# Two attention layers on one core: where the weighing stands among the second layer's scores

## The edit

The scores of the next step are issued one head at a time: those of head 0 ahead of the weighing of this step, those of head 1 behind it and ahead of the unit. The waits on the copied queries and keys are taken with head 0 alone. All else stays.

```diff
-                def scores(mb, s, last_pair=None):
+                def scores(mb, s, heads):
                     u, t = s // NT, s % NT
                     it, ss = mb * PAIRS + PAIRS + u, mb * S + S + s
-                    if t == 0:
+                    if t == 0 and 0 in heads:
                         pe.wait_ge(q_in, (it + 1) * COPIES)
                         pe.wait_ge(k0_in, (it + 1) * COPIES)
-                    if t == NT // 2:
+                    if t == NT // 2 and 0 in heads:
                         pe.wait_ge(k1_in, (it + 1) * COPIES)
-                    for j in range(2):
+                    for j in heads:
...
                 def step(kind, mb, s):
-                    if not (kind == "last" and s == S - 1):
-                        scores(mb, s + 1)
+                    ahead = not (kind == "last" and s == S - 1)
+                    if ahead:
+                        scores(mb, s + 1, (0,))
                     weigh(mb, s)
+                    if ahead:
+                        scores(mb, s + 1, (1,))
                     for unit in units(kind, s):
...
-                scores(-1, 0)
+                scores(-1, 0, (0, 1))
```

## What the kernel has to compute

```python
q = _conv1x1(x, Wq, bq).reshape(b, HEAD, dh, h, w) + PE      # dh = 32
k = _conv1x1(x, Wk, bk).reshape(b, HEAD, dh, h, w) + PE
v = _conv1x1(x, Wv, bv).reshape(b, HEAD, ch, h, w)           # ch = 64
...
qk = jnp.einsum('bhnd,bhdm->bhnm', q, k) * scale
qk = jax.nn.softmax(qk, axis=2)                              # over n, the queries
out = jnp.einsum('bhnm,bhmc->bhnc', qk, v)
out = out.transpose(0, 1, 3, 2).reshape(b, c, h, w)
out = _conv1x1(_mish(_conv1x1(out, W1, b1)), W2, b2) + x
```

## Where the time went without the edit

| | |
|---|---|
| time, median of 3 runs | 4001.27 us (3990.59 to 4004.5) |
| the profiled execution | 3992.95 us, span 3991.2 us |
| layer 1, first to last scores | 2454.5 to 3916.4 us of the span |
| PE busy | 3709.4 us, 93% |
| DVE busy | 2353.8 us, 59% |
| ACT busy | 1974.0 us, 49% |
| POOL busy | 1804.8 us, 45% |
| idle of PE before layer 1's scores, ended by ACT's exponential | 21.1 us, 46 times |
| idle of PE before layer 1's weighing, ended by DVE's `vs` | 4.2 us, 8 times |
| mean granted clock of TensorE | 0.969 |

### Its profile

The page is one execution under the profiler, slowest core; times in us unless marked ns, Lnnn a source line. Parts: engine busy times, 40 slices in busy tenths (PEclk is TensorE's granted clock), DMA queues, the critical chain, the costliest instruction groups (busy, mean ns, idle before and its releaser), DMA issues. The chain is left out here.

```text
span 3991.2 us, 49570 instructions
## 1 busy us (share of the span) xinstructions
PE 3709.4 (93%) x14816; PEld 2150.8 (54%) x14816; DVE 2353.8 (59%) x2860; ACT 1974.0 (49%) x2799; POOL 1804.8 (45%) x951
## 2 busy tenths in 40 slices
PE   4889999999999999999999865899999999999997
PEld 3556555556456456455555323455555555555554
DVE  4455564664654655554644522677777676868675
ACT  1244444344354444444454442556656575757564
POOL 0356576576576675675776762012122131303030
PEclk7999999999999999999999987999999999999998
DMA  6244434444353443445353104336353544546352
GB/s 209 82 143 139 151 92 146 140 115 141 114 150 123 128 148 105 130 144 153 96 156 112 41 22 127 87 86 206 98 181 115 166 128 148 170 121 201 96 160 77
DMA packets 241686, 513.63 MB, mean 129 GB/s; under 512 B 45008, under 2 KB 50768, under 8 KB 239344
## 3 DMA queue, kind: packets, MB, share of 16 engines
q1 hardware_dynamic: 239344, 509.51, 42.4%
q10 hardware_dynamic: 2048, 0.53, 0.1%
HBM read 326.65 MB, written 115.34 MB: 111 GB/s over the span
## 5 line engine op out<-in xcount | busy, mean ns | idle before, releaser
L1293 POOL TENSOR_TENSOR zacc<-zacc,prob 128x1024 f32<-128x1024 f32 x448 | 1088.2, 2434 | 456.6 <-ACT prob L835 456.5
L1129 DVE TENSOR_REDUCE nmax<-ps_s 128x1 f32<-128x1024 f32 x512 | 626.4, 1223 | 755.0 <-PE ps_s L654 753.1
L835 ACT ACTIVATE prob<-ps_t 128x1024 f32<-128x1024 f32 x512 | 524.8, 1025 | 1010.0 <-PE ps_o L670 505.8
L1843 ACT ACTIVATE prob<-ps_s,nmax 128x1024 f32<-128x1024 f32 x512 | 569.5, 1113 | 503.9 <-DVE nmax L1972 500.8
L1972 DVE TENSOR_REDUCE nmax<-ps_s 128x1 f32<-128x1024 f32 x512 | 602.3, 1218 | 230.1 <-PE ps_s L1674 215.0
L670 PE MATMUL ps_o<-prob,vt 128*64 128x512 f32 x2048 | 508.7, 618 | 1.1 <-ACT prob L835 1.1
L1686 PE MATMUL ps_o<-prob,vs 128*64 128x512 f32 x2048 | 499.9, 609 | 5.1 <-DVE vs L1983 4.2
L635 PE MATMUL ps_t<-qa,ka 128*128 128x512 f32 x1024 | 456.4, 446 | 32.5 <-ACT prob L835 26.8
L636 PE MATMUL ps_t<-qb,kb 70*128 70x512 f32 x1024 | 408.1, 399 | 0.0
L654 PE MATMUL ps_s<-ka,qa 128*128 128x512 f32 x1024 | 354.6, 428 | 40.8 <-DMA ka<-mask_rows 24.8
L544 PE MATMUL ps_f<-x0h,wqk 128*128 128x512 f32 x960 | 347.5, 403 | 18.8 <-DVE sl L1110 17.3
(11 more groups left out here) (226 smaller groups left out, 5480.3 us busy)
## 6 DMA issues: line engine op xcount, KB each, us to landing
wm<-split_weights SPq DMA_DIRECT2D x114, 512.0 KB, 4.3
split_queries_keys<-sh SPq DMA_DIRECT2D x128, 256.0 KB, 2.0
split_queries_keys<-sl SPq DMA_DIRECT2D x128, 256.0 KB, 2.2
wqk<-split_qk_weights SPq DMA_DIRECT2D x60, 512.0 KB, 4.4
xraw<-in_x SPq DMA_DIRECT2D x8, 2048.0 KB, 7.7
qa<-split_queries_keys SPq DMA_DIRECT2D x64, 256.0 KB
ka<-split_queries_keys SPq DMA_DIRECT2D x64, 256.0 KB
qb<-split_queries_keys SPq DMA_DIRECT2D x64, 256.0 KB
```

What stands on the lines that cost most here:

```text
L835: act.activation(prob[SLOT[i]][:], ps_t[:], ACT.Exp).then_inc(exp_ok, 1)
L1129: dve.tensor_reduce(nmax[:, at:at + 1], ps_s[:], AX_X, ALU.max, negate=True).then_inc(max_ok, 1)
L1293: pool.tensor_tensor(zacc[j][:], zacc[j][:], prob[SLOT[2 * s + j]][:], ALU.add).then_inc(zacc_ok, 1)
L1843: act.activation(prob[SLOT[i + j]][:], ps_s[j][:], ACT.Exp, bias=nmax[:, n:n + 1], accum_out=zsum[:, n:n + 1]).then_inc(exp_ok, 1)
```

## Expected

TensorE was taken to bound the kernel from the second layer's first full batch on, at 5.76 us a step. Terms of 36, 14, 21 and 14 us made 85 us more: 4085 us, range 4035 to 4135.

## Timing with the edit

Change in run time: +2.6%.

The change makes the kernel slower: 4102.35 us, the median of 4 runs (4096.51 to 4110.45), against 4002.59 us for the kernel before in the same session. The ratio is 1.026, with a 95% interval from 1.024 to 1.0285. The profiled execution took 4096.81 us, its span is 4095.0 us. The work is the same: 49,570 instructions both times.

What follows compares the result with a forecast made beforehand.

Steps and rivals of the forecast that it cites:

- steps without a convolution unit: 21 steps in the first and last batch, 4.03 us each before, would each take 1.7 us more: 36 us.
- changes of head pair: ScalarE's copy of the output stands before the weighing in place of reciprocal and `vs`: about 0.5 us, some 28 times, 14 us.
- other work of VectorE and ScalarE: Extra half-size VectorE operations between maximum and `vs`, or a full ScalarE load with a gap: 3 us a batch, 21 in all.
- base excess of the round: 0.06 us a step, adding 14 us, though 5.75 stood against 5.76 us in the 235 other steps.
- the round closes in one step: vs, weighing, second head's scores, maximum, exponential, next vs: formerly over two steps, now one, 5.75 us; 1.99 us slack spent.
- The way to no slower: More overlap than the rows show; steps without units fall back to about 4 us, time stays 4000; chance of same 0.04.

## Review

### Why the prediction was right, and which of its terms were off

The prediction said 4085 us in a range of 4035 to 4135, slower. Measured were 4102 us, 2.6% above the kernel before; layer 1 grew by 101 us, 85 were forecast. The mechanism was right. Of the terms of the sum (36 us for steps without a convolution unit, 14 for changes of head pair, 21 for other work of VectorE and ScalarE, 14 for a base excess of the round) the first was too small for want of a cause, the clock; the third was too small and the fourth should not have been there, and these two cancelled by luck.

**The main cause: the round closes in one step.** In the kernel before, the way from `vs` to the `vs` that hangs on it spanned two steps, and in most steps of the loop `vs` was ready some 1.9 us before its weighing; in the kernel after it is 0.1 us, and TensorE's waits for `vs` went from 4.2 to 73.7 us. The prediction said that with the second head's scores behind the weighing, the way from `vs` over the weighing, these scores, their maximum and their exponential to the next `vs` is gone through in every step and takes 5.75 us. The trace after shows 5.69 us, piece by piece, and 5.76 us are TensorE's own work in a step with a unit. In the steps that have no convolution unit this is what a step takes, where it took 4.03 us before. Two runs bear it out from both sides. With the scores moved to the middle of the weighing, those steps took 4.82 us. With the weighing ahead of both heads' scores, which adds one more maximum, steps of the loop took 6.80 us, where the sum of the pieces had given 6.84, and the kernel took 4347 us.

**The steps without a unit: 36 us forecast, 52 measured.** With the split kept only in steps with a unit they fell back to 4.03 us and the kernel took 4038 us instead of 4102. What the prediction left out is TensorE's clock. In the steps of 5.7 us TensorE waits about half the time, and the granted clock of 6 us windows fell from 1.00 to 0.72 and 0.78, means of the two levels of 1.2 and 2.4 GHz. A weighing at the lower level takes 3.46 us instead of 1.94, and as it lies in the round, the step takes 7 to 8.3 us. In the kernel before TensorE was busy about 3.3 us of 4 in these steps and its granted clock was 1.00. When TensorE was given three extra pairs of matmuls in that waiting time, the clock stayed at 1.00, nearly all these steps took 5.68 us and the kernel 4077 us, 25 us less for more work. The page TensorE: Matmul & The Clock Gate of the Trainium skill, section Part 1, says that the full rate is what activity releases and not the default; these runs agree. At the full clock alone the term is 31 us (21 x 5.70 less the 89.0 of before); the forecast of 36 stood 5 us over that, mostly since two of the 21 steps had taken 5.7 us before and had nothing to lose.

**The steps with a unit: 49 us forecast, 49 measured, the equality by luck.** Three terms were named. An excess of the round over TensorE's 5.76 us, 0.06 us a step or 14 us in all, does not exist. It did not follow from the prediction's own round of 5.75 us either, which is under 5.76. Undisturbed steps take 5.76 us before and after, with `vs` ready 0.10 us ahead of the weighing. The change of head pair was put at 0.5 us each, 14 us in all; the four of a loop of 32 steps grew by 0.95, 0.29, 0.39 and 0.51 us, means of six loops, and all of them by 15 us. The last term, other work of VectorE and ScalarE that lost its slack, was put at 3 us in 32 steps, 21 in all. It took 4.1 in 32 steps of the loop and 34 in all, of which 4.8 are in the first three steps of the layer. Both can be read in the timeline of the kernel after. At a change of pair ScalarE's copy ends last:

```profile
3107.60 1.02 ACT L1887 ACTIVATE stage<-ps_o 128x1024 f32<-128x1024 f32 x1
...
3108.75 1.94 PE L1686 MATMUL ps_o<-prob,vs 128*64 128x512 f32 x8 [0.88 <-ACT stage L1887]
```

The dearest step of a loop's 32 took 7.18 us (3139.00 to 3146.18) and was one of 5.76 before. It has two conversions of ScalarE ahead of the exponentials:

```profile
3141.86 0.61 ACT L1872 ACTIVATE mish<-hid 128x512 fp32r<-128x512 f32 x1
...
3142.38 1.05 ACT L1894 ACTIVATE ah<-stage 128x1024 fp32r<-128x1024 f32 x1
...
3143.33 1.10 ACT L1846 ACTIVATE prob<-ps_s,nmax 128x1024 f32<-128x1024 f32 x1
...
3144.41 1.10 ACT L1846 ACTIVATE prob<-ps_s,nmax 128x1024 f32<-128x1024 f32 x1
...
3146.18 1.94 PE L1686 MATMUL ps_o<-prob,vs 128*64 128x512 f32 x8 [0.88 <-DVE vs L1986]
```

The kernel before had the same list of work on ScalarE and took 5.76 us for this step: there `vs` ended at 3091.17 and the weighing began at 3091.60, so the slack covered the list and 0.43 us of it were left.

A third kind of lateness was not in the forecast. VectorE's `vs` itself is sometimes slow, as here, where it takes 0.91 us:

```profile
3117.04 4.23 POOL L2171 TENSOR_TENSOR mish<-hid,mish 128x512 fp32r<-128x512 f32 x3
...
3120.52 0.91 DVE L1986 TENSOR_TENSOR vs<-vt,zinv 128x128 f32<-128x128 f32 x1
...
3121.48 1.94 PE L1686 MATMUL ps_o<-prob,vs 128*64 128x512 f32 x8 [0.51 <-DVE vs L1986]
```

Of the 256 `vs` of the kernel after, 28 take 0.46 to 0.92 us, the others 0.29. Each of the 28 overlaps an operation of GpSimd, and none of the others does. The kernel before has 28 slow ones too, of up to 1.19 us, and its slack hid most of that; now three steps of each 32 that end with a slow `vs` grew by 0.28, 0.54 and 0.28 us.

That the lost slack is the cause was tested with a round shorter by half a weighing at the same load of TensorE, for which part of the weighing was left out: 32 steps of the loop went from 192.4 to 188.6 us, against 186.2 before. The rest, 2.5 us in 32 steps or some 15 us in the six loops, stays with a shorter round. In the dearest steps of that run VectorE is late beside GpSimd in two (`vs` of 1.19 us, an operation before `vs` of 2.67 in place of 0.68), and ScalarE has its longest list in one. Whether the gap between the two heads adds to it was not separated.

**The way to no slower** that the prediction named was that the steps without units would overlap and stay near 4 us. They do not: every piece of the round waits for the one before it, and in each of them TensorE idles some 2.5 us until `vs` is there.

### What to carry to other kernels

Before an instruction is moved in an engine's list, follow the dependent chain from one of its executions back to the next, count over how many steps it spreads, and divide: here the same pieces went from two steps to one, and a slack of 2 us to 0.1 without one instruction more. Where the chain then stays just under the busiest engine's time, plain steps show nothing and every irregular step pays, so the price is read from the irregular steps. And where a change makes TensorE wait for half of a stretch, as here, a lower clock there belongs among the terms, above all if matmuls lie in the chain.

### What the runs showed of the hardware beyond what was expected

- Matmuls that only repeat work made a stretch faster: three more pairs per step kept the granted clock at 1.00 instead of about 0.7 and took 20 us off layer 1.
- One further change per step between matmuls of 128 and of 64 columns cost 0.33 us with no wait shown in such a step (6.09 us against 5.76).
- A small VectorE operation took up to three times as long beside GpSimd: in the kernel after `vs` took 0.29 us alone, 228 times, and 0.46 to 0.92 beside one of its operations, 28 times. The maxima of the scores took 1.21 to 1.23 us each, whether alone or, as some 150 of them, beside GpSimd. Why the two differ was not tested.
